# Gate logits from rounded weights and their remainder held side by side: one 16-column product a block in place of two of 8 columns

## The chip, the cores and the metric

The kernel runs on the 8 cores of one Trainium2 chip, two dies of four cores. Every core executes the same program on its own inputs: core `c` takes batch element `c // 4` and a quarter of its 4096 tokens, 1024 tokens in 8 tiles of 128. There is no traffic between cores. The metric is the device time of the slowest core, in microseconds (us).

## The reference, cut to what matters

One transformer layer on `x` of shape (2, 4096, 2048), fp32:

```
x = x + attention(layernorm(x)) @ Wo
x = x + ffn(layernorm(x))

ffn(h):
    logits = h @ gate_w                       # (.., 2048) @ (2048, 8)
    scale  = sum of the two largest of the 8 logits
    shared = square(relu(h @ up_w)) @ down_w  # 2048 -> 8192 -> 2048
    moe    = (h @ expert_weight) * scale      # 2048 -> 2048
    return layernorm(shared + moe) * ln_gamma + ln_beta
```

The change concerns the 8 logits of each token alone. They are computed to better than bf16: `h` is held as a bf16 part and a bf16 remainder, and so is `gate_w`, and of the four products three are summed (the product of the two remainders is left out).

## The kernel before, in words

Five programs run side by side, one an engine, joined by semaphores. The order of work on each is written out by hand.

**Stages of a core.** First (about 0 to 190 us of the span) all 4096 rows of `x` are normalized and projected into keys, values and queries. Then comes a narrow attention part for the six earlier query tiles. From about 244 to 392 us runs the wide loop, 35 steps `a` over 32 pairs of a head and a query tile (lines 822 to 862 on TensorE, 1078 to 1110 on VectorE). Each step does scores, softmax, transposes of the probabilities and values for its pairs; woven into it, a quarter of a token tile's output projection (`output_projection`, L553), the residual and its statistics (`residual`, L947 and L950), the second norm (`rounded` L962, `second_norm` L937), and once in four steps the gate of one tile. Then come the expert product (L607, 4 column blocks by 8 tiles, to about 511 us), the up and down products of the feed-forward part (L898, L918, to about 1395 us), and the last norm and output.

**The gate of a tile.** `rounded` writes the normalized rows as bf16 (`xn2b`), `second_norm` as fp32 (`xn2f`); GpSimd subtracts them into the remainder `xn2lob` (L505), and DMA transposes of the sync queue turn both (L398, L405) into `xn2Tv` and `xloT`. `gate(tt)` (L565) then issues on TensorE, for each of the 16 blocks of 128 features, a product of `xn2Tv` with `wgh` and one with `wgl` (L574), 8 columns each, and after that 16 products of `xloT` with `wgh` (L577), all into the same 8 columns of PSUM. The 128x128 block of tokens is the stationary operand, so each of the 48 products has its own weight load.

**Its reader.** `top_two(tt)` (L968) on VectorE takes the eight values sorted straight out of PSUM (`max`, L973), waits for its own result, and adds the first two (L975) into the column that `expert_out` on ScalarE uses as a scale. In step `a = 11 + 4 tt` TensorE's order is: scores, transposes of the probabilities, `gate(tt)`, output projection, further transposes, values. VectorE's order in that step is: maximum over the scores (L1085), `top_two(tt)`, reciprocal of the softmax sum (L1095), the diagonal of reciprocals (L1099), then the residual, which reads the output projection. The diagonal is needed by TensorE's transposes of the next step. Tiles 0 to 5 have their gate inside the loop; `gate(6)` follows it (L864), and `gate(7)` stands between expert products (L884).

**The gate weights.** `wgf` holds the fp32 gate weights; ScalarE rounds them into `wgh` (L1288), VectorE subtracts into `wgl` (L1061), both once, near 195 and 212 us.

**Memory.** The small tensors `wgh`, `wgl` and `stat` (one column of 4 bytes for each statistic) are allocated ahead of `arena`, which holds all large buffers.

Of the kernel before, what the change touches and what calls it, by code (L numbers as in the profile page):

```python
# [7 lines left out]
F32 = mybir.dt.float32  # L8
BF16 = mybir.dt.bfloat16
U8 = mybir.dt.uint8  # L10
AF = mybir.ActivationFunctionType
AX = mybir.AxisListType
# [8 lines left out]
KD = 16  # L21
# [128 lines left out]
def build_program():  # L150
# [13 lines left out]
    out = nc.dram_tensor("out", [TQ, D], F32, kind="ExternalOutput").ap()  # L164
    x1sp = nc.dram_tensor("x1sp", [TQ, D], F32, kind="Internal").ap()

    with ExitStack() as stack:
        sem = lambda name: stack.enter_context(nc.semaphore(name))

        def own(name, n, dt):  # L170
            return stack.enter_context(nc.sbuf_tensor(name, [128, n], dt))
# [4 lines left out]
        tabs = misc[:, 2 * NTR * KINDS:2 * NTR * KINDS + 4 * 768].bitcast(F32)  # L176
        qtc_v, qts_v, ktc_v, kts_v = tabs[:, 0:128], tabs[:, 128:384], tabs[:, 384:512], tabs[:, 512:768]
        nmk, vsc, lsb, sv16 = own("nmk", 6 * NKEY, F32), own("vsc", 1, F32), own("lsb", H, F32), own("sv16", H, F32)
        wgf, wgh, wgl = own("wgf", KD * 8, F32), own("wgh", KD * 8, BF16), own("wgl", KD * 8, BF16)
        stat = own("stat", 200, F32)  # L180
        ARN = 196 * 1024
        arena = own("arena", ARN, U8)
        PSA = stack.enter_context(nc.psum_tensor("PSA", [128, 4096], F32))
# [6 lines left out]
        def pv(c0, n, p0=0, p1=128):  # L190
            return PSA[p0:p1, c0:c0 + n]
# [37 lines left out]
        xn2Tv = av(64, KD * 1024, BF16).rearrange("p (k c) -> p k c", k=KD)  # L229
        xloT = misc[:, 0:2 * KD * 128].bitcast(BF16).rearrange("p (k c) -> p k c", k=KD)  # L230
# [11 lines left out]
        hb += [av(WUO[(HB + 4) % NWU] + 2 * i, 1024, BF16) for i in range(2)]  # L242
        hb += [av(WUO[(HB + 5) % NWU], 1024, BF16)]
        hblk = lambda m: hv[:, m % 8, :] if m < HB else hb[m - HB]
        wghv = wgh.rearrange("p (k c) -> p k c", k=KD)
        wglv = wgl.rearrange("p (k c) -> p k c", k=KD)

        def col(c, n=1):
            return stat[:, c:c + n]
# [3 lines left out]
        rs_c = lambda i: 64 + i % 4  # L253
        ng_c = lambda i: 68 + i % 4
        nm_c = lambda i: 72 + i % 4
        TOP, GATE = 180, 188

        d_c, d_em, d_w, d_tab, d_nm, d_wg = sem("d_const"), sem("d_emat"), sem("d_pool"), sem("d_tab"), sem("d_nmask"), sem("d_wg")
        d_wq, d_wkv, d_wo, d_wm = sem("d_wq"), sem("d_wkv"), sem("d_wo"), sem("d_wmask")
# [9 lines left out]
        s_eps, s_zero, s_wgh, s_wgl, s_sv = sem("s_eps"), sem("s_zero"), sem("s_wgh"), sem("s_wgl"), sem("s_sv")  # L269
# [17 lines left out]
        s_wo, s_x1, s_xn2b, s_lo, s_x1b = sem("s_wo"), sem("s_x1"), sem("s_xn2b"), sem("s_lo"), sem("s_x1b")  # L287
        s_gtr, s_gt, s_gl, s_top, s_gate = (sem("s_gtr"), sem("s_gt"), sem("s_gl"), sem("s_top"),
                                            sem("s_gate"))
        s_we, s_y0, s_up, s_h, s_hs, s_dn, s_y = (sem("s_we"), sem("s_y0"), sem("s_up"), sem("s_h"),  # L290
                                                  sem("s_hs"), sem("s_dn"), sem("s_y"))
        s_yn, s_yg, s_z, s_od, s_op = sem("s_yn"), sem("s_yg"), sem("s_z"), sem("s_out_dve"), sem("s_out_pool")
# [65 lines left out]
        gcol = lambda tt: 2560 + 128 if tt < NSIDE - 1 else 3584  # L358
# [183 lines left out]
        def tensor_program(e):  # L542
# [22 lines left out]
            def gate(tt):  # L565

                if tt < NSIDE:
                    e.wait_ge(d_xh, 16 * (tt + 1))
                    e.wait_ge(d_xl, 16 * (tt + 1))
                else:  # L570
                    e.wait_ge(s_gt, 8)
                for k in range(KD):
                    for w_ in (wghv, wglv):
                        e.matmul(pv(gcol(tt), 8), xn2Tv[:, k, 128 * tt:128 * (tt + 1)], w_[:, k, :],  # L574
                                 start=(k == 0 and w_ is wghv), stop=False)
                for k in range(KD):
                    op = e.matmul(pv(gcol(tt), 8), xloT[:, k, :], wghv[:, k, :], start=False, stop=(k == KD - 1))  # L577
                op.then_inc(s_gl)

            def probability_transposes(n, g):  # L580
# [143 lines left out]
            for s in range(NSTEP):  # L724
# [29 lines left out]
                if s == PPSTEP:  # L754
# [3 lines left out]
                    for k in range(KD):  # L758
                        e.matmul(pv(0, 256, 0, NPOOL), XP[:, k, 0, :], wkvb[:, k, 256:512],
                                 start=(k == 0), stop=(k == KD - 1))  # L760
                    for k in range(KD):
                        op = e.matmul(pv(256, NPOOL), wkvb[:, k, 0:128], XP[:, k, 0, :],
                                      start=(k == 0), stop=(k == KD - 1))
                    op.then_inc(s_pp)
                    e.wait_ge(s_sw, 2)
                    for cs in range(2):
                        for k in range(KD):
                            w_ = wkvb[:, k, 128:256] if cs == 0 else wsw[:, k].rearrange("p j t i -> p (j t i)")
                            for h in range(2):
                                op = e.matmul(pv(512 * (1 + h), 8 * NPOOL), w_,  # L770
                                              XP[:, k, 1 + 16 * h + cs:1 + 16 * h + cs + 15:2, :],
                                              start=(cs == 0 and k == 0), stop=(cs == 1 and k == KD - 1))
# [11 lines left out]
            for m in range(LKEY):  # L784
                e.matmul(pv(3072, 256, 0, PKEY), ematb[:, 64:128], V2v[:, m, :], start=(m == 0), stop=False)
            e.matmul(pv(3072, 256, 0, PKEY), ematb[0:NPOOL, 0:64], V2v[0:NPOOL, 8, :],
                     start=False, stop=True).then_inc(s_vm)
# [34 lines left out]
            for a in range(NWS):  # L822
# [14 lines left out]
                tt, seg = side(a, 0)  # L837
# [8 lines left out]
                if 0 <= a - 3 < NW and (a - 3) % 2 == 1:  # L846
# [7 lines left out]
                    for kt in range(wloc(n) + 1):  # L854
                        sz, vt = (NPOOL, 8) if kt == wloc(n) else (128, kt)
                        for half in range(2):
                            kvh = 2 * (m // 4) + half
                            op = e.matmul(pv(2560, 128, 64 * half, 64 * half + 64),
                                          V2v[0:sz, vt, 64 * kvh:64 * kvh + 64],
                                          PTs[(n - 1 + half) % 3][0:sz, 128 * kt:128 * kt + 128],  # L860
                                          start=(kt == 0), stop=(kt == wloc(n)))
# [28 lines left out]
            for g in range(NG):  # L890
                for m in range(8 * g, 8 * g + 8):
# [3 lines left out]
                    for seg in range(2):  # L895
                        pb = 2 * (m % 2) + seg
                        for k in range(KD):
                            op = e.matmul(pv(512 * pb, 512), wub[m % NWU][:, k, :],  # L898
                                          xn2Tv[:, k, 512 * seg:512 * (seg + 1)],
                                          start=(k == 0), stop=(k == KD - 1))  # L900
# [6 lines left out]
                for tt in range(NQT):  # L907
                    for c in range(4):
# [5 lines left out]
                        for p in parts:  # L914
                            for k in range(8):
                                if tt == 0 and c == 0:
                                    e.wait_ge(s_hs, 8 * p + k + 1)
                                op = e.matmul(pv(512 * (4 + c), 512), hblk(8 * p + k)[:, 128 * tt:128 * (tt + 1)],  # L918
                                              wdb[p % 2][:, k, 512 * c:512 * (c + 1)],
                                              start=(p == parts[0] and k == 0), stop=(p == g and k == 7))  # L920
# [3 lines left out]
        def vector_program(e):  # L924
# [43 lines left out]
            def top_two(tt):  # L968

                e.wait_ge(s_gl, tt + 1)  # L970
                if tt >= 1:
                    e.wait_ge(s_gate, tt)
                e.max(col(TOP, 8), pv(gcol(tt), 8)).then_inc(s_top)  # L973
                e.wait_ge(s_top, tt + 1)
                e.tensor_reduce(out=col(GATE + tt), in_=col(TOP, 2), axis=AX.X, op=ALU.add).then_inc(s_gate)  # L975

# [17 lines left out]
            for s in range(NSTEP + 1):  # L994
# [25 lines left out]
                if s == PPSTEP + 1:  # L1020
# [4 lines left out]
                        out=kall.rearrange("p (h i c) -> p h i c", h=2, i=8),  # L1025
                        in0=pv(512, 1024).rearrange("p (h x) -> p h x", h=2)[:, :, 0:8 * NPOOL]
                            .rearrange("p h (i c) -> p h i c", i=8),
                        in1=ocm[:].rearrange("p (h i) -> p h i", h=2).unsqueeze(3).broadcast_to([128, 2, 8, NPOOL]),
                        op=ALU.mult).then_inc(s_kp)
                    e.wait_ge(s_kp, 1)  # L1030
                    e.tensor_reduce(out=kgeo[:], in_=kall.rearrange("p (i c) -> p c i", i=16), axis=AX.X,
                                    op=ALU.add).then_inc(s_kp)
# [6 lines left out]
            for a in range(6 + 1):  # L1039
                if a == 1:  # L1040
                    queries(6, 1, 2)
                if a < 6:
                    u = a
                    nx = col(84 + 16 * (u % 2), 16)
                    e.wait_ge(s_ns, u + 1)
                    if u >= 2:
                        e.wait_ge(s_np, u - 1)
                    e.tensor_tensor(
                        out=sN[u], in0=pv(0, 1024).rearrange("p (h c) -> p h c", h=H)[:, :, 0:nk(u)],
                        in1=nmk[:, NKEY * u:NKEY * u + nk(u)].unsqueeze(1).broadcast_to([128, H, nk(u)]),  # L1050
                        op=ALU.min).then_inc(s_na)
                    e.wait_ge(s_na, u + 1)
                    e.tensor_reduce(out=nx, in_=sN[u], axis=AX.X, op=ALU.max).then_inc(s_nx)
                    e.wait_ge(s_nx, u + 1)
                    e.tensor_tensor(out=sN[u], in0=sN[u], in1=nx.unsqueeze(2).broadcast_to([128, H, nk(u)]),
                                    op=ALU.subtract).then_inc(s_nb)
                if a == 0:
                    queries(6, 0, 3)
                    e.wait_ge(d_wg, 16)
                    e.wait_ge(s_wgh, 1)  # L1060
                    e.tensor_tensor(out=wgl[:], in0=wgf[:], in1=wgh[:], op=ALU.subtract).then_inc(s_wgl)  # L1061
                if a >= 1:
                    u = a - 1
                    P = PN[u][:, :, 0:nk(u)]
                    tot, rec = col(116 + 16 * (u % 2), 16), col(148 + 16 * (u % 2), 16)
                    e.wait_ge(s_np, u + 1)
                    e.tensor_reduce(out=tot, in_=P, axis=AX.X, op=ALU.add).then_inc(s_nsum)
                    e.wait_ge(s_nsum, u + 1)
                    e.reciprocal(rec, tot).then_inc(s_nr)
                    e.wait_ge(s_nr, u + 1)  # L1070
                    e.tensor_tensor(out=P, in0=P, in1=rec.unsqueeze(2).broadcast_to([128, H, nk(u)]),
                                    op=ALU.mult).then_inc(s_nn)
                if a == 3:
                    queries(7, 0, 3)
                if a == 5:
                    queries(7, 1, 2)

            for a in range(NWS):
# [8 lines left out]
                tt, seg = side(a, 11)  # L1087
# [13 lines left out]
                tt, seg = side(a, 4)  # L1101
# [6 lines left out]
                tt, seg = side(a, 0)  # L1108
# [51 lines left out]
            tt = NQT - 1  # L1160
# [14 lines left out]
        def scalar_program(e):  # L1175
# [109 lines left out]
                        e.copy(out=KT2[p0:p0 + 32, j // 2, LW:LW + NPOOL], in_=pv(256, NPOOL, 32 * j, 32 * j + 32)  # L1285
                               ).then_inc(s_ks)
            e.wait_ge(d_wg, 16)
            e.copy(out=wgh[:], in_=wgf[:]).then_inc(s_wgh)  # L1288
            e.wait_ge(s_pz, 3)
            def narrow_exp(u):  # L1290

# [125 lines left out]
```

## Time and profile before

| | us |
|---|---|
| three runs | 1415.41, 1419.38, 1652.45 |
| their median | 1419.38 |
| the profiled execution | 1413.33 |
| span of its slowest core (core 2) | 1411.8 |
| spans of all cores | 1398.1 to 1411.8 |
| TensorE busy | 1290.7 (91%) |
| VectorE busy | 498.6 (35%) |
| ScalarE busy | 324.1 (23%) |
| GpSimd busy | 233.9 (17%) |

The span runs from the first to the last instruction of a core. Busy time of TensorE counts from a product's start to its modelled end, and products overlap, so the pace of a row of products is read from their start times. In the profile, PE is TensorE, PEld its weight loads, DVE VectorE, ACT ScalarE, POOL GpSimd and SP the sync engine with its DMA queue. PEclk is the granted TensorE clock, 1.00 being 2.4 GHz and 0.50 1.2 GHz.

### The profile page before, as it was taken

The numbers are of one execution on the slowest core, as the hardware profiler recorded it, in microseconds if no ns is written. First come the engines' busy times: TensorE is split into PE (matmuls) and PEld (weight loads), VectorE is DVE, ScalarE is ACT, GpSimd is POOL, SyncE is SP. The second block draws the span as 40 slices with busy tenths as digits, with TensorE's granted clock in tenths as the row PEclk, the third lists the DMA queues.
The fourth block names the chain that finished last, engine by engine and source line by source line (L and its number), as shares of the span: only waits on it lengthen the run. The fifth ranks groups of instructions, "written<-read, shape, count | busy, mean of one in ns | idle before, by whom it ended". The sixth has DMA issues, their size and how long they took to land.

```text
span 1411.8 us, 19471 instructions; the slowest of 8 cores (1398.1 to 1411.8 us)
## 1 busy us (share of the span) xinstructions
PE 1290.7 (91%) x7209; PEld 609.7 (43%) x7209; DVE 498.6 (35%) x861; ACT 324.1 (23%) x606; POOL 233.9 (17%) x193
## 2 busy tenths in 40 slices
PE   1259886999899999999999999999999999999996
PEld 1135443344544444444444444444444444444443
DVE  6549827778520000320330230241131132002445
ACT  4548835446521111001001001001100100110211
POOL 1114312244430000000000000000000000000663
PEclk9999998999799999999999999999999999999998
DMA  9998419677489648129109309408606804833234
GB/s 237 274 226 275 155 20 207 141 212 181 118 131 168 104 67 155 18 39 169 31 17 169 55 0 153 86 0 127 112 1 100 139 1 74 150 60 120 90 134 164
DMA packets 73771, 165.14 MB, mean 117 GB/s; under 512 B 34512, under 2 KB 45392, under 8 KB 65360
## 3 DMA queue, kind: packets, MB, share of 16 engines
q0 software_dynamic: 31696, 86.72, 38.2%
q1 hardware_dynamic: 41984, 77.18, 17.5%
q8 instruction: 60, 0.98, 0.3%
q14 instruction: 31, 0.25, 0.1%
HBM read 226.49 MB, written 16.78 MB: 172 GB/s over the span
## 4 chain that ended last, share of the span: by engine, by line
PE 78%; DMA 12%; DVE 3%; issue 3%; ACT 2%; POOL 2%; DVEq 0%; ACTq 0%; SPq 0%; POOLq 0%
PE PSA L918 30%; PE PSA L898 29%; PE PSA L607 6%; PE PSA L632 5%; DMA arena<-xb 3%; PE PSA L553 3%; DMA arena<-wo 3%; DMA arena<-we 2%; DMA arena<-wu 2%; DMA arena<-wq 2%; PE PSA L625 1%; PE PSA L770 1%; DVE arena L1085 1%; POOL arena L502 1%; DVE arena L937 1%
## 5 line engine op out<-in xcount | busy, mean ns | idle before, releaser
L898 PE MATMUL PSA<-arena 128*128 128x512 bf16 x2048 | 443.3, 379 | 1.6 <-ACT arena L1208 1.1
L918 PE MATMUL PSA<-arena 128*128 128x512 bf16 x1952 | 428.6, 379 | 3.6 <-DVE arena L1120 3.6
L898 PEld LDWEIGHTS PSA<-arena 128*128 128x128 bf16 x2048 | 200.2, 98 | 243.8 <-issue 2.9
L918 PEld LDWEIGHTS PSA<-arena 128*128 128x128 bf16 x1952 | 190.9, 98 | 235.0 <-issue 6.4
L1132 DVE TENSOR_TENSOR arena<-PSA,arena 128x512 f32<-128x512 f32 x224 | 154.9, 692 | 252.0 <-PE PSA L918 252.0
L1368 ACT ACTIVATE arena<-PSA 128x1024 bf16<-128x1024 f32 x61 | 62.5, 1024 | 697.2 <-PE PSA L898 697.2
L1120 DVE TENSOR_TENSOR arena<-arena 128x1024 bf16<-128x1024 bf16 x61 | 42.2, 692 | 480.4 <-ACT arena L1368 480.4
L632 PE MATMUL PSA<-arena 128*128 128x512 bf16 x384 | 101.1, 394 | 16.2 <-DMA arena<-wq 14.0
L607 PE MATMUL PSA<-arena 128*128 128x512 bf16 x512 | 111.3, 379 | 1.5 <-DMA arena<-we 1.5
L531 POOL DMA_DIRECT2D arena<-wu x59 | 31.3, 530 | 374.5 <-PE PSA L898 374.5
L931 DVE BATCH_NORM_STATS2 stat<-arena 128x6 f32<-128x512 f32 x128 | 78.9, 679 | 24.4 <-DMA arena<-xb 24.3
L607 PEld LDWEIGHTS PSA<-arena 128*128 128x128 bf16 x512 | 49.9, 98 | 61.4 <-issue 1.9
L553 PE MATMUL PSA<-arena 128*128 128x512 bf16 x256 | 68.2, 417 | 3.3 <-DMA arena<-wo 3.3
L525 POOL DMA_DIRECT2D arena<-wd x7 | 6.2, 890 | 389.7 <-PE PSA L918 333.6
L619 PE MATMUL PSA<-misc,arena 128*128 128x66 bf16 x384 | 26.2, 213 | 31.8 <-DMA misc<-pool 19.1
L632 PEld LDWEIGHTS PSA<-arena 128*128 128x128 bf16 x384 | 34.0, 101 | 45.5 <-issue 22.0
L502 POOL TENSOR_TENSOR arena<-arena 128x2048 f32<-128x2048 f32 x8 | 36.2, 4526 | 80.1 <-DVE arena L937 80.1
L625 PE MATMUL PSA<-identb,arena 128*128 128x128 bf16 x224 | 23.1, 237 | 26.6 <-ACT arena L1264 26.6
L1180 ACT ACTIVATE stat<-stat 128x1 f32<-128x1 f32 x48 | 14.6, 303 | 137.3 <-DVE stat L1153 89.6
L536 POOL TENSOR_TENSOR arena<-arena 128x2048 f32<-128x2048 f32 x7 | 31.6, 4512 | 80.7 <-ACT arena L1379 80.7
L1208 ACT ACTIVATE arena<-PSA,stat 128x512 f32<-128x512 f32 x32 | 22.0, 687 | 89.9 <-PE PSA L607 89.9
L1264 ACT CAST arena<-PSA 128x330 bf16<-128x330 f32 (+1 forms) x72 | 36.9, 591 | 17.6 <-PE PSA L619 17.5
(130 smaller groups left out, 880.1 us busy)
## 6 DMA issues: line engine op xcount, KB each, us to landing
arena<-xb SPq DMA_DIRECT2D x40, 1024.0 KB, 9.0
arena<-wu POOLq DMA_DIRECT2D x64, 512.0 KB, 12.3
arena<-wd POOLq DMA_DIRECT2D x8, 4096.0 KB, 30.3
arena<-we POOLq DMA_DIRECT2D x4, 2048.0 KB, 25.4
x1sp<-arena SPq DMA_DIRECT2D x8, 1024.0 KB, 4.2
arena<-x1sp SPq DMA_DIRECT2D x8, 1024.0 KB, 6.9
out<-arena SPq DMA_DIRECT2D x7, 1024.0 KB, 4.8
arena<-wq POOLq DMA_DIRECT2D x8, 512.0 KB, 14.8
```

Source lines behind the costliest of these rows:

```text
L502: e.tensor_tensor(out=xqt[tt % 3], in0=xqt[tt % 3], in1=betv, op=ALU.add).then_inc(s_x1b)
L553: op = e.matmul(pv(512 * bank, 512), OTv[:, k, 128 * tt:128 * (tt + 1)], wov[:, k, 512 * seg:512 * (seg + 1)], start=(k == 0), stop=(k == 7))
L607: op = e.matmul(pv(512 * (i % 4), 512), xn2Tv[:, k, 128 * tt:128 * (tt + 1)], web[c % 2][:, k, :], start=(k == 0), stop=(k == KD - 1))
L625: op = e.matmul(pv(512 * (G % 4) + 128 * i, 128), x[:, 128 * (k0 + i):128 * (k0 + i + 1)], identb[:], start=True, stop=True)
L632: op = e.matmul(pv(512 * bank, 512), xnT[xslot(t)][:, k, :], w[:, k, cols], start=(k == 0), stop=(k == KD - 1))
L898: op = e.matmul(pv(512 * pb, 512), wub[m % NWU][:, k, :], xn2Tv[:, k, 512 * seg:512 * (seg + 1)], start=(k == 0), stop=(k == KD - 1))
L918: op = e.matmul(pv(512 * (4 + c), 512), hblk(8 * p + k)[:, 128 * tt:128 * (tt + 1)], wdb[p % 2][:, k, 512 * c:512 * (c + 1)], start=(p == ...
L931: e.bn_stats(col(bn + 6 * s, 6), part(s)).then_inc(s_bn)
L1120: e.tensor_tensor(out=hblk(m), in0=hblk(m), in1=hblk(m), op=ALU.mult).then_inc(s_hs)
L1132: e.tensor_tensor(out=yv[:, tt, cs], in0=pv(512 * (4 + c), 512), in1=yv[:, tt, cs], op=ALU.add).then_inc(s_y)
L1264: e.copy(out=XP[:, k0:k0 + n, :, 2 * ORDER[t]:2 * ORDER[t] + 2], in_=pv(512 * (G % 4), KINDS * n).rearrange("p (k n c) -> p k n c", k=n, c ...
L1368: e.activation(out=hblk(m), in_=pv(1024 * (m % 2), 1024), func=AF.Relu).then_inc(s_h)
```

## The change

`wgh` and `wgl` become one tensor `wg2` with 16 columns a block: columns 0 to 7 the rounded weights, 8 to 15 the remainder. One product of 16 columns takes the place of two of 8; its two halves go to 16 columns of PSUM. The remainder of the tokens is multiplied with the first half as before. VectorE adds the two halves into eight new columns of `stat` and takes the maximum from there. `stat` grows by four columns.

```
-        wgf, wgh, wgl = own("wgf", KD * 8, F32), own("wgh", KD * 8, BF16), own("wgl", KD * 8, BF16)
-        stat = own("stat", 200, F32)
+        wgf, wg2 = own("wgf", KD * 8, F32), own("wg2", KD * 16, BF16)
+        stat = own("stat", 204, F32)
...
-        TOP, GATE = 180, 188
+        TOP, GATE, LOGIT = 180, 188, 196
...
                 for k in range(KD):
-                    for w_ in (wghv, wglv):
-                        e.matmul(pv(gcol(tt), 8), xn2Tv[:, k, 128 * tt:128 * (tt + 1)], w_[:, k, :],
-                                 start=(k == 0 and w_ is wghv), stop=False)
+                    e.matmul(pv(gcol(tt), 16), xn2Tv[:, k, 128 * tt:128 * (tt + 1)], wg2v[:, k, :],
+                             start=(k == 0), stop=False)
                 for k in range(KD):
-                    op = e.matmul(pv(gcol(tt), 8), xloT[:, k, :], wghv[:, k, :], start=False, stop=(k == KD - 1))
+                    op = e.matmul(pv(gcol(tt), 8), xloT[:, k, :], wg2v[:, k, 0:8], start=False, stop=(k == KD - 1))
...
-                e.max(col(TOP, 8), pv(gcol(tt), 8)).then_inc(s_top)
+                e.tensor_reduce(out=col(LOGIT, 8), in_=pv(gcol(tt), 16).rearrange("p (h c) -> p c h", h=2),
+                                axis=AX.X, op=ALU.add).then_inc(s_lg)
+                e.wait_ge(s_lg, tt + 1)
+                e.max(col(TOP, 8), col(LOGIT, 8)).then_inc(s_top)
...
-                    e.tensor_tensor(out=wgl[:], in0=wgf[:], in1=wgh[:], op=ALU.subtract).then_inc(s_wgl)
+                    e.tensor_tensor(out=wg2v[:, :, 8:16], in0=wgfv, in1=wg2v[:, :, 0:8],
+                                    op=ALU.subtract).then_inc(s_wgl)
...
-            e.copy(out=wgh[:], in_=wgf[:]).then_inc(s_wgh)
+            e.copy(out=wg2v[:, :, 0:8], in_=wgfv).then_inc(s_wgh)
```

## Rows read from the trace of the kernel before

**Rows 1.** The page's chain that ended last: shares of the span by engine.

```profile
PE 78%; DMA 12%; DVE 3%; issue 3%; ACT 2%; POOL 2%; DVEq 0%; ACTq 0%; SPq 0%; POOLq 0%
```

**Rows 2.** Chain of waits from 180 to 440 us: start us, us, what.

```profile
287.13 0.95 PE PSA L574 x32
288.08 0.41 PE PSA L577 x16
288.49 3.37 PE PSA L553 x8
...
305.26 3.30 PE PSA L553 x8
...
324.14 1.75 PE PSA L553 x8
...
417.93 0.79 PE PSA L574 x32
```

**Rows 3.** Groups by line and shape: busy us, mean ns, idle us before, releaser.

```profile
L574 PE MATMUL PSA<-wgh,arena 128*128 128x8 bf16 x128 | 7.5, 167 | 0.5 <-DMA misc<-arena 0.3
...
L577 PE MATMUL PSA<-wgh,misc 128*128 128x8 bf16 x128 | 4.4, 167 | 0.0
...
L973 DVE MAX8 stat<-PSA 128x8 f32<-128x8 f32 x8 | 1.4, 174 | 31.9 <-PE PSA L577 31.9
...
L975 DVE TENSOR_REDUCE stat<-stat 128x1 f32<-128x2 f32 x8 | 1.2, 155 | 0.8
```

**Rows 4.** Timeline of TensorE, first and last of gate 0's 32 products: start, duration.

```profile
287.13 0.17 PE L574 MATMUL PSA<-wgh,arena 128*128 128x8 bf16 x1
...
287.92 0.17 PE L574 MATMUL PSA<-wgl,arena 128*128 128x8 bf16 x1
```

**Rows 5.** Timeline of TensorE, first and last of gate 6's 32 products.

```profile
382.53 0.17 PE L574 MATMUL PSA<-wgh,arena 128*128 128x8 bf16 x1 [0.30 <-DMA misc<-arena]
...
383.36 0.17 PE L574 MATMUL PSA<-wgl,arena 128*128 128x8 bf16 x1
```

**Rows 6.** Timeline near 193 us: 16 products of 48 columns and the next line.

```profile
193.37 0.58 PE L762 MATMUL PSA<-arena 128*128 128x48 bf16 x16
...
193.79 0.48 PE L770 MATMUL PSA<-arena 128*128 128x384 bf16 x2
```

**Rows 7.** Timeline of VectorE at gate 0: in brackets the idle time before.

```profile
288.60 0.17 DVE L973 MAX8 stat<-PSA 128x8 f32<-128x8 f32 x1 [0.37 <-PE PSA L577]
...
291.96 0.69 DVE L947 SCALAR_TENSOR_TENSOR arena<-PSA,arena 128x512 f32<-128x512 f32 x1 [1.85 <-PE PSA L553]
```

**Rows 8.** Timeline of VectorE at gate 2.

```profile
324.32 0.17 DVE L973 MAX8 stat<-PSA 128x8 f32<-128x8 f32 x1 [0.48 <-PE PSA L577]
324.60 0.15 DVE L975 TENSOR_REDUCE stat<-stat 128x1 f32<-128x2 f32 x1
...
326.00 0.69 DVE L947 SCALAR_TENSOR_TENSOR arena<-PSA,arena 128x512 f32<-128x512 f32 x1 [0.52 <-PE PSA L553]
```

**Rows 9.** Groups by line and shape: two other reductions of VectorE.

```profile
L1031 DVE TENSOR_REDUCE kgeo<-arena 128x48 f32<-128x768 f32 x1 | 1.5, 1461 | 0.1
...
L1053 DVE TENSOR_REDUCE stat<-arena 128x16 f32<-128x768 f32 x1 | 1.0, 953 | 0.1
```

**Rows 10.** Groups by line and shape: preparation of the gate weights.

```profile
L1288 ACT CAST wgh<-wgf 128x128 bf16<-128x128 f32 x1 | 0.3, 298 | 0.0
L1061 DVE TENSOR_TENSOR wgl<-wgf,wgh 128x128 bf16<-128x128 f32 x1 | 0.3, 279 | 0.0
```

**Rows 11.** Chain of waits: the transfer on it between the attention stages.

```profile
207.16 37.30 DMA arena<-wo
```

**Rows 12.** Stretches: PE, PEld, DVE, ACT, POOL busy us (count), PEclk, DMA share, GB/s.

```profile
288.00:292.00 4.00, 4.00 (x29) 1.46 (x25) 1.12 (x8) 0.85 (x2) 4.00 (x2) 0.57 0.80 295
...
309.00:366.00 57.00, 53.38 (x523) 26.93 (x522) 49.42 (x109) 34.82 (x79) 25.70 (x6) 1.00 0.72 177
```

**Rows 13.** Groups by line: the expert product and the transfer it waited for.

```profile
L607 PE MATMUL PSA<-arena 128*128 128x512 bf16 x512 | 111.3, 379 | 1.5 <-DMA arena<-we 1.5
```

More of the change, by code:

```diff
@@ L244, in build_program @@
         hblk = lambda m: hv[:, m % 8, :] if m < HB else hb[m - HB]
-        wghv = wgh.rearrange("p (k c) -> p k c", k=KD)
-        wglv = wgl.rearrange("p (k c) -> p k c", k=KD)
+        wg2v = wg2.rearrange("p (k c) -> p k c", k=KD)
+        wgfv = wgf.rearrange("p (k c) -> p k c", k=KD)
         def col(c, n=1):
@@ L289, in build_program @@
                                             sem("s_gate"))
+        s_lg = sem("s_logits")
         s_we, s_y0, s_up, s_h, s_hs, s_dn, s_y = (sem("s_we"), sem("s_y0"), sem("s_up"), sem("s_h"),
```

## The prediction

> **What bounds the kernel now.** I read the page's chain first, then the chain in time order over the stretch with the gates, then the groups by shape, then single timelines. The chain that ended last is TensorE for 78% of the span [rows 1], so TensorE's time counts where a gate lies on the chain. It does: the chain passes through the 32 products of L574 and the 16 of L577 in all eight gates, of which the first and last L574 pieces stand in [rows 2]. But the whole item is small: a gate is 0.95 + 0.41 = 1.36 us of the chain, eight of them some 11 us in 1412, and only a third of that is touched. About 2% (28 us) is what a measurement of this kernel can tell from no change, so no reading of these rows can move the verdict; the question is the sign and size of a few us.
>
> **TensorE's part.** Removed are 16 weight loads and 16 products in each gate, 128 of each in all. Their listed 167 ns each [rows 3] is latency, not pace. The pace is in the start times: in gate 0 the 32 products begin from 287.13 to 287.92 us, 31 steps of 25.5 ns [rows 4]. In gate 6, where TensorE runs in a half-clock stretch, the same 31 steps take 0.83 us, 26.8 ns each [rows 5]. What remains gets wider, 16 columns instead of 8. No row has that shape with a 128x128 weight block; the bound from below is that width is free, as pace hardly changes with the clock. From above it is the 48-column products of L762: 16 of them and the step to the next line take 193.79 - 193.37 = 0.42 us, 26.3 ns each [rows 6], so even three times the new width costs under 1 ns more. I take the middle, 0.4 ns on 128 products, 0.05 us. The sum: 7 gates x 16 x 25.5 ns = 2.86 us, plus 16 x 26.8 ns = 0.43 us, less 0.05: **3.2 us** off TensorE's row, 0.41 us a gate.
>
> Those 25.5 ns a pair stand against a rule. The Trainium skill, TensorE: Matmul & The Clock Gate, section "LDWEIGHTS (loading the stationary operand)", gives a load of 128 columns as columns / 1.2 ns, 107 ns; if loads were not overlapped, 128 pairs would be worth an estimated 13.7 us. The trace disagrees for this stream (25.5 ns a pair, load included), so that saving is not in the sum.
>
> **VectorE's part.** Added in each `top_two` is a reduction of 16 PSUM elements to 8, and a wait for its own result. The trace has no such form. From below: the two-element reduction of L975 at 155 ns; near it, the 8-element MAX8 out of PSUM at 174 ns [rows 3]. From above: strided reading costs extra. L1031 (stride of 48 elements) takes 1461 ns for 768 elements where the contiguous L1053 takes 953 [rows 9], 0.66 ns an element more, so 16 elements add 11 ns on top of some 8 for the longer row: 0.19 us. With its wait, one operation that another depends on costs from start to start 324.60 - 324.32 = 0.28 us [rows 8]. MAX8 now reads from SBUF and may drop towards 155 ns. I take +0.28 us a tile, 2.2 us in all; bounds 0.24 and 0.32.
>
> What hides it: in gates 2 to 5 VectorE sits idle 0.48 us before MAX8, waiting for TensorE's gate, and 0.52 us before the residual L947, waiting for the output projection behind the gate [rows 8]. With the gate 0.41 us shorter both releases come 0.41 us earlier. VectorE's own row is 0.41 - 0.28 = 0.13 us earlier at L947, the projection 0.41 us; of the 0.52 us, 0.24 is left, and TensorE still decides. In gate 0 the second idle time is 1.85 us [rows 7], more cover, because the projection there runs at the low clock. What is queued behind the new wait on VectorE (reciprocal, diagonal, residual) serves ScalarE's sum and TensorE's transposes of the following step, which come after the projection and the next scores. Gates 6 and 7 have VectorE idle: of the 31.9 us that it waits before eight MAX8 [rows 3], nearly all is theirs. So the 2.2 us cost **nothing** while that cover holds. If it is gone at gates 0 to 5 and VectorE's row decides, gate 0 gives min(0.41, 0.37) - 0.28 = 0.09 us instead of 0.41, the other five 0.13, 0.74 us together, and with gates 6 and 7 the whole gives about 1.6 us.
>
> **The rest.** Rounding and subtracting the weights (L1288 298 ns, L1061 279 ns [rows 10]) keep their element counts with pieces of 8. They lie at or after 195 us, ahead of the 37.3 us in which the chain is the transfer of `wo` [rows 11]; that hides them, and without it the bound is a doubling of both, 0.6 us. No DMA is added or moved, no queue reordered. PSUM columns 8 to 15 were free. `stat` grows by 16 bytes, so `arena` and every transfer into it start at another address; no row prices that. Below: nothing, or even a gain of the same size; above: with DMA on 12% of the chain, 169 us [rows 1], 1% of it is 1.7 us. I take nothing. Behind the gates the saving is carried on: expert weights are loaded on a signal of TensorE's own progress, and the 1.5 us that it waits for one [rows 13] moves with it. Sum: **-3.2 us**.
>
> **The rivals.**
>
> *VectorE takes over* (14%). As worked out, -1.6 us. For it: VectorE is busy 49.42 of 57 us in 309 to 366 [rows 12]; against it the idle times of [rows 7, 8].
>
> *The clock comes back* (15%). Directly behind gate 0 the granted clock falls, 0.57 over the 4 us from 288, against 1.00 in 309 to 366 [rows 12]. The eight products of L553 take 3.37 us there and, behind gate 1, 3.30 us, which shows the low clock too, against 1.75 at gate 2 [rows 2]: 1.6 us lost each. What TensorE did before the fall includes the gate's tiny products. If the shorter gate keeps the clock up in both, another 3.1 us go (VectorE's row then decides 0.1 of it): -6.3 us.
>
> *The clock falls more often, and the kernel is slower* (14%). Shifting every gate by some tenths and thinning TensorE's work between waits could bring the fall to gates 2, 3, 4 and 5, where the clock is now 1.00. Price 1.6 us each at the projection behind them; from two such falls on the gain is gone, with four it is -3.2 + 6.4 = **+3.2 us**. Against it: in 309 to 366 TensorE is busy 53.38 of 57 us [rows 12], and the change takes 1.6 us of that away in four places. The Trainium skill, same page, section "What's actually happening", says that the low clock is the default and activity lifts it; by that rule less work cannot help the clock, which favours this rival over the last one, while the trace only shows that both levels occur within the same loop.
>
> *It doesn't do what it says* (5%): 16 columns are paced at twice 8. Then TensorE saves nothing, and of VectorE's 0.28 us the 0.52 us cover hides all: 0 us. [Rows 6] speaks against it.
>
> **The numbers.** My forecast, -3.2 us, has 52%. Against the profiled execution, 1413.3 us, it gives 1410.1; the rivals give 1411.7, 1407.0, 1416.5 and 1413.3. The median of the three runs is 1419.38, 6 us over the profiled one, and pulled up by a run of 1652; the two others, 1415.4 and 1419.4, average 1417.4, 4.1 us above the profiled time. A median of new runs should stand like these two: 1410.1 + 4.1 = **1414.2**. Range: from 1407.0 less 2 us of scatter (the two runs stand 2 us each side of their mean) = 1405, to 1419.4 + 3.2 + 2 = 1424.6, so 1405 to 1424; it takes in all cases, the address's bound and the scatter. All cases lie within 7 us, a quarter of 2%: within 2% 97%, faster 1.5%, slower 1.5% for what no row tells of.
>
> **What would show it.** Right: L574 with 128 products, 16 starts in about 0.40 us and L577 beginning 0.41 us after the first; a new reduction near 190 ns on VectorE and MAX8 0.28 us behind it; the idle time before MAX8 still above zero at gates 2 to 5 and the idle time before L947 down from 0.52 to about 0.24; the chain still through the gates with L574 pieces near 0.5 us; gate 7 beginning about 2.9 us ahead of 417.93 [rows 2]. Wrong: 16 starts spread over 0.8 us; no idle time before L947; PEclk below 1 at gates 2 to 5 or back to 1 at 288 and 305; a longer stage before 244 us, which would point to the moved addresses.

## The result

The changed kernel takes 1413.27 us in the median of 18 runs (lowest 1409.61), the kernel before 1418.95 us in 18 runs (lowest 1415.24). The ratio is **0.9966, interval [0.9956, 0.9976]**, so 4.8 us less, between 3.4 and 6.2. Runs far above the rest (1522 and 1648 us among them) are left out of the ratio on both sides. The predicted 1414.2 us is 0.9 us above the median, and the predicted range holds it; the predicted difference of -3.2 us lies just outside the interval, on its small side.

From the page of the kernel after (slowest core: core 7): busy time by engine, and the chain that ended last by engine, the latter against [rows 1].

```profile
PE 1286.7 (91%) x7081; PEld 606.7 (43%) x7081; DVE 500.1 (35%) x869; ACT 324.3 (23%) x606; POOL 233.9 (17%) x193
...
PE 79%; DMA 10%; DVE 3%; issue 3%; ACT 2%; POOL 2%; DVEq 0%; ACTq 0%; SPq 0%; POOLq 0%
```

TensorE has 7081 products instead of 7209, the 128 that were to go, and VectorE 8 instructions more. The limit is the same engine. The groups of the gate, by line and shape (busy us, mean ns, idle us before), against [rows 3]:

```profile
L574 PE MATMUL PSA<-wg,arena 128*128 128x16 bf16 x128 | 4.5, 171 | 0.8 <-DMA misc<-arena 0.6
...
L973 DVE TENSOR_REDUCE stat<-PSA 128x8 f32<-128x16 f32 x8 | 1.4, 174 | 29.4 <-PE PSA L577 29.2
L976 DVE MAX8 stat<-stat 128x8 f32<-128x8 f32 x8 | 1.4, 170 | 0.8
```

The new reduction takes 174 ns; MAX8 out of SBUF takes 170 where it took 174 out of PSUM. The pace of the wider products is in the timeline of TensorE at gate 0, merged here (start, time from the first start to the last end):

```profile
293.47 0.55 PE L574 MATMUL PSA<-wg,arena 128*128 128x16 bf16 x16
```

Taking off one product's latency of 0.17 us leaves 0.38 us for 15 steps, 25.3 ns each: 16 columns cost what 8 did [rows 4]. The chain of waits of the kernel after, at gates 0, 1 and 2 (start, us, what):

```profile
293.48 0.54 PE PSA L574 x16
294.02 0.40 PE PSA L577 x16
294.42 1.76 PE PSA L554 x8
...
309.18 1.76 PE PSA L554 x8
...
326.12 1.75 PE PSA L554 x8
```

Two things are to be seen. A gate is 0.94 us instead of 1.36. And the output projection behind gates 0 and 1 takes 1.76 us, where [rows 2] have 3.37 and 3.30. The stretches of this core (busy us of PE, PEld, DVE, ACT, POOL, then PEclk, DMA share, GB/s) say why, against [rows 12]:

```profile
293.00:297.00 4.00, 4.00 (x51) 2.17 (x51) 3.13 (x11) 1.71 (x5) 4.00 (x2) 1.00 0.78 253
297.00:309.00 12.00, 11.63 (x104) 5.62 (x103) 10.95 (x26) 6.16 (x18) 5.80 (x2) 1.00 0.88 206
309.00:366.00 57.00, 53.54 (x483) 25.94 (x479) 50.37 (x119) 34.43 (x77) 30.00 (x8) 1.00 0.74 192
```

The granted clock does not fall behind gates 0 to 4 of this core. VectorE at gate 2 of the same core (idle time before in brackets), against [rows 8]:

```profile
326.30 0.17 DVE L973 TENSOR_REDUCE stat<-PSA 128x8 f32<-128x16 f32 x1
...
326.57 0.17 DVE L976 MAX8 stat<-stat 128x8 f32<-128x8 f32 x1
326.85 0.15 DVE L978 TENSOR_REDUCE stat<-stat 128x1 f32<-128x2 f32 x1
...
327.98 0.69 DVE L947 SCALAR_TENSOR_TENSOR arena<-PSA,arena 128x512 f32<-128x512 f32 x1 [0.25 <-PE PSA L554]
```

MAX8 comes 0.27 us behind the reduction, and the idle time before the residual is down from 0.52 to 0.25 us. The idle time before the search, 0.48 us in [rows 8], is 0.07 us now, which is 0.41 less. At gate 0 of the same core less is left before the residual:

```profile
296.07 0.08 DVE L1103 DVE_READ_ACCUMULATOR arena<-identb,stat 128x1 f32 x1
296.27 0.69 DVE L947 SCALAR_TENSOR_TENSOR arena<-PSA,arena 128x512 f32<-128x512 f32 x1
```

The residual starts 0.12 us after the operation before it ends, where [rows 7] had 1.85 us.

**Where the time went, by stage.** The two profiled spans are nearly equal (1411.8 and 1411.7 us), because the stages ahead of the loop took longer in this execution: the loop's first output projection begins at 252.81 us on core 7, where the kernel before has it at 244.7 on core 2. From there to the first expert product (L607) it is 141.0 us against 147.7. From here on I call this stretch the loop time and give its median over the 8 cores of a profile: 146.4 us before, 140.4 after. And I count falls: how often, over the 8 cores and gates 0 to 4, the granted clock drops to 0.50 within 2.5 us of a gate's first product. Before it is 13 (five cores have two), after it is 1. These counts take in every low stretch between the loop's beginning and gate 4. They leave out two others that the kernel before and the changed kernel share: the clock is low as the loop begins, and again around gates 5 and 6. That last stretch, before (core 2) and after (core 7):

```profile
366.00:388.00 22.00, 18.43 (x206) 11.38 (x207) 7.62 (x24) 10.06 (x24) 8.55 (x2) 0.53 0.42 98
...
366.00:390.00 24.00, 19.54 (x188) 11.66 (x188) 10.01 (x28) 11.42 (x28) 8.54 (x2) 0.57 0.39 97
```

### The profile page after: what moved, and what is told of

It reads as the page before. It is cut to its first block, busy times and chain, and to the rows that moved or that the text cites. A ratio compares the mean times of both kernels' runs of the same rounds, so it can differ in the third digit from the quotient of the medians.

```text
span 1411.7 us, 19231 instructions; the slowest of 8 cores (1402.1 to 1411.7 us)
## 1 busy us (share of the span) xinstructions
PE 1286.7 (91%) x7081; PEld 606.7 (43%) x7081; DVE 500.1 (35%) x869; ACT 324.3 (23%) x606; POOL 233.9 (17%) x193
## 3 DMA queue, kind: packets, MB, share of 16 engines
q1 hardware_dynamic: 41984, 77.18, 17.4%
## 4 chain that ended last, share of the span: by engine, by line
PE 79%; DMA 10%; DVE 3%; issue 3%; ACT 2%; POOL 2%; DVEq 0%; ACTq 0%; SPq 0%; POOLq 0%
PE PSA L918 30%; PE PSA L898 29%; PE PSA L607 8%; PE PSA L632 5%; DMA arena<-xb 3%; DMA arena<-wo 3%; PE PSA L554 2%; DMA arena<-wu 2%; DMA arena<-wq 2%; PE PSA L770 1%; PE PSA L625 1%; POOL arena L503 1%; DVE arena L937 1%; DVE arena L947 1%; DVE arena L1089 1%
## 5 line engine op out<-in xcount | busy, mean ns | idle before, releaser
L607 PE MATMUL PSA<-arena 128*128 128x512 bf16 x512 | 111.2, 379 | 0.0
L607 PEld LDWEIGHTS PSA<-arena 128*128 128x128 bf16 x512 | 49.9, 98 | 59.7
## 6 DMA issues: line engine op xcount, KB each, us to landing
arena<-wq POOLq DMA_DIRECT2D x8, 512.0 KB, 15.2
```

What stands on the lines that cost most here:

```text
L607: op = e.matmul(pv(512 * (i % 4), 512), xn2Tv[:, k, 128 * tt:128 * (tt + 1)], web[c % 2][:, k, :], start=(k == 0), stop=(k == KD - 1))
```

## The experiments

All ratios are against the kernel before, from runs on the same chip. Differences in us are the ratio less 1, times 1418. A fall is one behind gates 0 to 4, as counted above.

| run | small products in a gate | ratio, interval | us | falls, 8 cores | loop, us |
|---|---|---|---|---|---|
| before | 48 | | | 13 | 146.4 |
| changed | 32 | 0.9966 [0.9956, 0.9976] | -4.8 | 1 | 140.4 |
| e1 addresses only | 48 | 0.9998 [0.9981, 1.0015] | -0.3 | 8 | 144.3 |
| e2 old addresses | 32 | 0.9966 [0.9951, 0.9981] | -4.8 | 2 | 140.6 |
| e3 VectorE's part | 48 | 1.0005 [0.9990, 1.0021] | +0.7 | 11 | 144.4 |
| e4 TensorE's part | 32 | 0.9975 [0.9957, 0.9993] | -3.5 | 3 | 141.4 |
| e5 two dense products more | 32 | 0.9978 [0.9963, 0.9993] | -3.1 | 4 | 142.2 |
| e6 64 small products | 64 | 1.0042 [1.0024, 1.0061] | +6.0 | 19 | 148.8 |
| e7 gate behind | 48 | 0.9946 [0.9927, 0.9965] | -7.7 | 0 | 138.1 |
| e8 gate behind | 32 | 0.9939 [0.9924, 0.9955] | -8.6 | 0 | 138.9 |
| e9 search behind | 32 | 0.9992 [0.9977, 1.0008] | -1.1 | 3 | 143.9 |
| e10 e8 without the sum | 32 | 0.9953 [0.9937, 0.9970] | -6.7 | 0 | 137.6 |
| e11 changed again | 32 | 0.9971 [0.9954, 0.9988] | -4.1 | 0 | 140.3 |
| e12 e8 again | 32 | 0.9951 [0.9935, 0.9968] | -6.9 | 0 | 138.5 |

### The addresses

```
-        stat = own("stat", 200, F32)
+        stat = own("stat", 204, F32)
```

> The kernel before with four more columns in stat and nothing else, so that arena and all transfers into it stand at the changed kernel's addresses. Theory A (the gain of 4.8 us is the shorter gate, and the granted clock that no longer falls behind it): no change, within 1 us of the kernel before, and TensorE's L770 begins near 191 to 194 us as before. Theory B (the addresses move the time of the front stage, where L770 began 4 us later in the changed kernel's profile): 2 to 4 us slower, L770 at 195 us or later on every core; the gate change alone would then be worth 7 us or more. Theory C (the addresses gave the gain): 3 to 5 us faster.

Measured: no difference, 0.9998 [0.9981, 1.0015]; L770 began between 193.5 and 198.8 us over the cores. And the other way round, the changed kernel at the old addresses:

```
-        stat = own("stat", 204, F32)
+        stat = own("stat", 200, F32)
...
-                e.tensor_reduce(out=col(LOGIT, 8), ...
+                e.tensor_reduce(out=wgf[:, 0:8], ...
...
-                e.max(col(TOP, 8), col(LOGIT, 8)).then_inc(s_top)
+                e.max(col(TOP, 8), wgf[:, 0:8]).then_inc(s_top)
```

> The changed kernel with the eight summed logits written into the idle fp32 gate weights instead of new columns of stat, so that arena stays where it was before. Theory A: 4.8 us faster than before, like the changed kernel (3.4 to 6.2). Theory B: 7 to 8 us faster. Theory C: within 1 us of the kernel before.

Measured: 4.8 us faster, the same as the changed kernel; L770 began between 193.2 and 200.3 us. Theories B and C fall. The later L770 in the changed kernel's profile comes at either address, and without the change too: e7, with the old products at the old addresses, has it between 193.5 and 200.2 us. So it belongs to the execution.

### One part at a time

VectorE's part alone (made from e2):

```
-                    e.matmul(pv(gcol(tt), 16), xn2Tv[...], wg2v[:, k, :], start=(k == 0), stop=False)
+                    for h_ in range(2):
+                        e.matmul(pv(gcol(tt) + 8 * h_, 8), xn2Tv[...],
+                                 wg2v[:, k, 8 * h_:8 * h_ + 8], start=(k == 0 and h_ == 0), stop=False)
```

> The VectorE part alone, at the old addresses: still two products of 8 columns a block, but into the two halves, which VectorE adds. 0.28 us more on VectorE in each gate. If the idle time before the residual covers it, as predicted: 0 us (within 1). If VectorE decides in the loop: up to 1.7 us slower for the six gates in it. Theory A adds that the clock still falls behind gates 0 and 1 on most cores, as the gate is as long as before.

Measured: 1.0005 [0.9990, 1.0021], and 11 falls. The timeline of VectorE in e3 at gate 2 (core 2) shows the cover:

```profile
320.28 0.17 DVE L974 TENSOR_REDUCE wgf<-PSA 128x8 f32<-128x16 f32 x1 [0.47 <-PE PSA L578]
320.56 0.17 DVE L977 MAX8 stat<-wgf 128x8 f32<-128x8 f32 x1
...
321.96 0.69 DVE L948 SCALAR_TENSOR_TENSOR arena<-PSA,arena 128x512 f32<-128x512 f32 x1 [0.25 <-PE PSA L554]
```

With the gate as long as before, VectorE still waits 0.47 us ahead of it; the reduction's 0.28 us come out of the 0.52 us before the residual [rows 8], and 0.25 are left. The part costs nothing that can be measured (the interval allows up to 3.0 us).

TensorE's part alone (made from e2; it leaves the remainder of the gate weights out of the logits):

```
-                e.tensor_reduce(out=wgf[:, 0:8], ...).then_inc(s_lg)
-                e.wait_ge(s_lg, tt + 1)
-                e.max(col(TOP, 8), wgf[:, 0:8]).then_inc(s_top)
+                e.max(col(TOP, 8), pv(gcol(tt), 8)).then_inc(s_top)
```

> The TensorE part alone, at the old addresses: one product of 16 columns a block, and the maximum read straight from the first eight, so the remainder of the weights is left out of the logits. By the sum 3.2 us faster; by theory A 4.8 us, like the whole change, with no more than two clock falls behind gates 0 to 5 over all eight cores; if VectorE's part costs something in the whole change, this is up to 1.7 us faster still.

Measured: 3.5 us faster (1.0 to 6.1), 3 falls where at most 2 were expected, and loop steps equal to the changed kernel's (16.9 to 17.0 us from gate to gate). So the gain is TensorE's, as far as these intervals tell, and they show nothing that the reduction takes of it.

### Is it the small products, or the length of a step?

Falls separate the kernels with 48 small products (13, 8, 11: 1.3 a core) from those with 32 (1, 2, 3: 0.25 a core). That could still be a coincidence of the shorter step. e5 makes the step long again with dense work, e6 makes the gate longer with small work.

```
 # e5, from the changed kernel, behind gates 0 to 4
+                for _ in range(more):
+                    e.matmul(pv(512 * bank, 512), OTv[:, 0, 128 * tt:128 * (tt + 1)],
+                             wov[:, 0, 512 * seg:512 * (seg + 1)], start=True, stop=True)
                 for k in range(8):
```

> The changed kernel, with two more 128x512 products behind gates 0 to 4: the first product of the output projection is issued three times into the same place, some 0.43 us, so these steps are as long again as before the change (17.3 to 17.4 us from gate to gate without a fall, against 16.9 to 17.0), but with 32 small products in a gate, not 48. Theory F (the granted clock falls because of the time that TensorE spends on small products in a row): few falls behind gates 0 to 4, at most 3 over the eight cores as with 32 products so far, and a time 2.1 us above the changed kernel, 2 to 3 us below the kernel before. Theory P (the length of a step decides where a fall hits): 8 to 13 falls over eight cores as before the change, and a time within 1.5 us of the kernel before.

Measured: 3.1 us faster than before (1.0 to 5.2), so 1.7 us above the changed kernel, and 4 falls. Steps without a fall are 17.4 us, as intended. Theory F had at most 3 falls and 2.1 us, theory P 8 to 13 falls and a time within 1.5 us of before. The time alone can't part them, as its interval reaches down to 1.0 us; the count is nearer to F, one fall off. The two added products are dense work themselves, right where the falls begin, so e5 changes more than the length; e9 below has long steps without them. One of the falls, on core 0 behind gate 1, whose first product starts at 294.8 us:

```profile
292.00:296.00 4.00, 3.64 (x55) 2.10 (x54) 3.69 (x11) 1.74 (x5) 4.00 (x2) 0.99 0.78 188
296.00:300.00 4.00, 4.00 (x11) 1.17 (x9) 1.22 (x7) 0.85 (x2) 3.87 (x1) 0.59 0.63 262
```

e6 issues the 16 products of the token remainder twice, so that this remainder counts double in the logits.

```
 # e6, from the kernel before
-                for k in range(KD):
-                    op = e.matmul(pv(gcol(tt), 8), xloT[:, k, :], wghv[:, k, :], ...
+                for k in range(2 * KD):
+                    op = e.matmul(pv(gcol(tt), 8), xloT[:, k % KD, :], wghv[:, k % KD, :], ...
```

> The kernel before with 64 small products in a gate instead of 48: the 16 of the token remainder are issued twice, so the remainder counts double in the logits. 0.41 us more in each of eight gates, 3.3 us by the pace alone. Theory F: more falls than the 8 to 13 over eight cores seen with 48, about 1.5 us each, so 4 to 7 us slower. Theory P: falls as often as before or at other gates, 3.3 us slower.

Measured: 6.0 us slower (3.4 to 8.7) and 19 falls, 2.4 a core. The pace alone gives 3.3 us, 1.0 more fall a core at 1.5 to 1.6 us another 1.6, 4.9 together, inside the interval. With 32, 48 and 64 small products the falls are 0.2, 1.3 and 2.4 a core. e5 lies at 0.5, so the length or place of a step may have a share; on these small counts the larger share is the small work's.

### The gate behind the output projection

In all these falls the gate follows scores and short transposes, and the eight dense products come behind it. e7 and e8 move it behind them, the search for the two largest with it.

```
 # tensor_program
-                gt, gs = side(a, 11)
-                if gs == 0:
-                    e.wait_ge(s_wov, (a - 3) // 2)
-                    gate(gt)
                 tt, seg = side(a, 0)
...
                     output_projection(tt, seg, 6 + seg % 2)
+                gt, gs = side(a, 11)
+                if gs == 0:
+                    e.wait_ge(s_wov, (a - 3) // 2)
+                    gate(gt)
...
 # vector_program
-                tt, seg = side(a, 11)
-                if seg == 0:
-                    top_two(tt)
...
                     residual(tt, seg, 6 + seg % 2)
+                tt, seg = side(a, 11)
+                if seg == 0:
+                    top_two(tt)
```

> The kernel before with the gate's 48 products moved behind the output projection of the same step on TensorE, and the search for the two largest moved behind the residual on VectorE. The small products are then preceded by eight dense ones. Theory F, if what counts is the small work together with the sparse work just ahead of it: falls nearly gone (under 3 over eight cores), 1.5 to 2.5 us faster than before. VectorE no longer waits for the gate ahead of the diagonal, which can give up to 0.4 us a gate in the steps that it decides. If falls stay at 8 or more, the place in the step does not matter and the time is within 1 us of before.

Measured: 7.7 us faster than before (5.0 to 10.4), far more than expected, with no fall behind gates 0 to 4 on any core. The low stretch around gates 5 and 6 is still there (a mean granted clock of 0.60 on core 6 from 365 to 385 us). The kernel with the old two products, reordered, is at least as fast as the changed one. Steps from gate to gate are 16.5 to 16.6 us, 0.8 less than before. Core 6, its slowest, over gate 0 (first product at 290.2 us) and over gates 2 and 3:

```profile
290.00:294.00 4.00, 4.00 (x64) 2.54 (x63) 3.35 (x13) 2.28 (x7) 3.71 (x1) 1.00 0.65 262
...
309.00:355.00 46.00, 44.71 (x437) 22.84 (x435) 41.38 (x92) 30.07 (x64) 23.78 (x6) 1.00 0.80 196
```

> The changed kernel with the same reordering. With the last few falls gone too, and VectorE's waits shorter, 0 to 1.5 us faster than the changed kernel (5 to 6.5 us faster than before). If the added reduction, now behind the residual, delays the next step's maximum over the scores, which was not in VectorE's way before: up to 1.7 us slower than the changed kernel.

> The changed kernel with gate and search both moved behind, once more: 8.7 us faster than before (6.4 to 10.8), steps of 16.7 us, no fall behind gates 0 to 4.

Measured: 8.6 us faster than before (6.4 to 10.8), and 6.9 (4.5 to 9.2) when repeated, again with no fall behind gates 0 to 4. Steps are 16.7 us, **longer** than the 16.5 to 16.6 of e7 with its 16 products more. VectorE's timeline in e8 at gate 2 (core 2) suggests what decides now:

```profile
318.84 0.69 DVE L947 SCALAR_TENSOR_TENSOR arena<-PSA,arena 128x512 f32<-128x512 f32 x1 [0.18 <-PE PSA L554]
...
320.62 0.16 DVE L973 TENSOR_REDUCE stat<-PSA 128x8 f32<-128x16 f32 x1
320.88 0.17 DVE L976 MAX8 stat<-stat 128x8 f32<-128x8 f32 x1
321.15 0.15 DVE L978 TENSOR_REDUCE stat<-stat 128x1 f32<-128x2 f32 x1
321.34 1.28 DVE L1089 TENSOR_SCALAR_CACHE_REDUCE arena<-PSA 128x1072 f32<-128x1072 f32 x1
```

There is no idle time before the reduction, and the next maximum over the scores, for which TensorE's next scores wait, stands straight behind the search. So the reduction should now be in the way. e10 takes it out of e8 (the same edits as in e4, the old addresses included, so the weights' remainder is left out of the logits):

> The reordered kernel with 32 products, without VectorE's reduction, so that the remainder of the weights is left out. If VectorE sets the pace of the reordered loop, the 16.7 us from gate to gate go back to the 16.5 of the reordered kernel with 48 products, and TensorE's shorter gate shows nothing there: over six gates about 1.2 us faster than the reordered kernel with the sum. If the pace is TensorE's: steps of 16.3 or less.

Measured: steps of 16.4 us, 0.3 less than with the reduction, which is its 0.28 us in full, so the reduction was in the way; 6.7 us faster than before (4.3 to 8.9), which the runs can't tell from e12's 6.9. Against e7's 16.5 to 16.6, the 16 products fewer are worth 0.1 to 0.2 us there, so some of the pace is TensorE's too. In the reordered kernel the change gains 0.15 us of TensorE and loses 0.28 of VectorE in a step.

e9 asks which of the two moves counts; it moves only VectorE's search:

```
 # from the changed kernel, vector_program only
-                tt, seg = side(a, 11)
-                if seg == 0:
-                    top_two(tt)
...
                     residual(tt, seg, 6 + seg % 2)
+                tt, seg = side(a, 11)
+                if seg == 0:
+                    top_two(tt)
```

> The changed kernel with only VectorE's side of the reordering: the search for the two largest stands behind the residual, the 32 products stay ahead of the output projection on TensorE. Theory V (most of what the reordering won beyond the falls is that VectorE no longer waits for the gate ahead of reciprocal and diagonal): 16.7 us from gate to gate, as in the reordered kernel, against 17.0, and 2 to 4 us faster than the changed kernel. Theory T (it is TensorE's order that counts): steps of 17.0 us and no difference from the changed kernel.

Measured: steps of 17.7 us without a fall, longer than either theory had, and 0.9992 [0.9977, 1.0008], so most of the changed kernel's gain is given back. Both theories fall. VectorE at gate 2 of e9 (core 2):

```profile
333.04 0.69 DVE L947 SCALAR_TENSOR_TENSOR arena<-PSA,arena 128x512 f32<-128x512 f32 x1 [1.14 <-PE PSA L554]
...
334.81 0.16 DVE L973 TENSOR_REDUCE stat<-PSA 128x8 f32<-128x16 f32 x1
335.08 0.17 DVE L976 MAX8 stat<-stat 128x8 f32<-128x8 f32 x1
335.35 0.15 DVE L978 TENSOR_REDUCE stat<-stat 128x1 f32<-128x2 f32 x1
335.54 1.27 DVE L1089 TENSOR_SCALAR_CACHE_REDUCE arena<-PSA 128x1072 f32<-128x1072 f32 x1
```

VectorE waits 1.14 us for the projection, which still stands behind the gate, and has the search (0.73 us from 334.81 to 335.54) still to do when it could take the next scores. In the changed kernel's order the search fills that wait. So VectorE's move alone does not pay; with TensorE's (e8) it does, as the projection then ends early and VectorE has 0.18 us to wait instead of 1.14. TensorE's move alone was not run, so what each move is worth in e7 and e8 stays open.

e9 also bears on the length of a step: with 32 small products ahead, steps of 17.7 us, longer than the kernel before has, and no dense product added, it has 3 falls, not 8 to 13. One of them begins 0.2 us behind its gate's first product, the others 1.0.

### The changed kernel again

> The changed kernel once more, on the same chip as the others of this set: 4.8 us faster than before (3.4 to 6.2), no more than 3 falls behind gates 0 to 4 over eight cores.

Measured: 4.1 us faster (1.7 to 6.5), no fall behind gates 0 to 4, loop 140.3 us. The best version here is the reordered one: e7, e8 and e12 take 1410.79, 1410.69 and 1410.24 us in the median, against 1413.27 and 1414.12 for the changed kernel. The medians and the loop times (138.1, 138.9 and 138.5 against 140.4 and 140.3) say some 1.5 to 4 us; the intervals of e11 and e12 against the kernel before overlap, but the runs behind these two ratios, taken in the same set, average 1414.1 us (11 runs) and 1410.9 (9 runs): 3.2 us apart, with a standard error of 1.1. Between 48 and 32 small products in that order the runs decide nothing.

## Why the prediction was right or wrong

**The bound and the total.** The bound is right: the chain goes through the gates, and nothing reached 2%. That 1414.2 us came within 0.9 of the measured 1413.27 is in part luck: the 1417.4 us that it starts from is 1.5 under the measured 1418.95 of the kernel before, and the saving is 2.5 too small against the difference of the two medians.

**TensorE's term, -3.2 us.** Right in its size. The pace of the 16-column products is 25.3 ns; the middle I took was 0.4 ns above 25.5. Steps without a fall went from 17.3 or 17.4 us to 16.9 or 17.0 at gates 1 to 3, and from 15.2 to 14.8 at gate 0, as the 0.41 us foretold. The rival that 16 columns cost twice 8 is out. The Trainium skill, TensorE: Matmul & The Clock Gate, section "Wait — 56ns, not 53.3ns?", has starts no closer than about 25 ns however few the columns; the trace agrees, with 25 ns at 8 and at 16 columns. The load time of 107 ns that the Trainium skill gives on that page, weighed before, would have made this an estimated gain of 13.7 us; the measured one is 4.8.

**VectorE's term, nothing.** Right, and at gate 2 its working too: 0.27 us a tile where 0.28 was taken, 0.25 us of idle time left before the residual where 0.24 was worked out, and e3 at 1.0005. At gate 0 the working missed: the 1.85 us that it counted as cover came from the projection at the low clock, and with the clock kept up 0.12 us is left. That was still enough. The row that I bounded with [rows 9] came out at 174 ns, not 190. The rival in which VectorE takes over did not happen in this order of work; e8 and e10 show that it does in another, and that the cost is then the full 0.28 us.

**The rest, nothing.** Right for the addresses, which had no row: e1 and e2. The sign that I named for them, a longer stage ahead of the loop, did appear in the changed kernel's profile and does not come from the addresses: it is in profiles at the old ones as well (e2, e7).

**The clock, taken as unchanged.** This step failed. I set the sum at the clock of before and gave its return 15% and 6.3 us in all; the sign of being wrong that I named for it, PEclk back to 1 behind gates 0 and 1, is what came. The falls behind gates 0 and 1 were indeed gone on seven cores of eight. But the price of 3.1 us was that of one core with two falls, while the cores before had 13 falls together, 1.6 each, and the two further profiles with 48 products 1.2: on average 1.3 a core against 0.2 after. That is 1.1 x 1.6 = 1.8 us, and -3.2 - 1.8 = **-5.0 us** against the measured -4.8. This is an account of the average core, while the time is the slowest core's; over the runs behind the ratios the average core of e2 and e11 is 4.7 and 4.5 us shorter than before, which fits. The loop times say the same: 145.0 us in the mean of the three profiles with 48 products, 140.7 in the mean of the four with 32 (changed, e2, e4, e11), 4.3 less, and 0.4 of gate 7 behind the loop.

**More falls, the slower rival.** Wrong for this change, and on a wrong reading: I took less work on TensorE for something that can only bring the clock down. What the rows show ahead of these falls is the gate's small products: the falls begin 0.8 to 1.6 us behind a gate's first one in every profile with 48 or 32 products and both programs in the old order, and 0.8 to 2.3 us behind it with 64. More of the small products brought more falls (e6), fewer brought fewer. The Trainium skill, same page, section "What's actually happening", says that activity lifts the low clock. The runs do not contradict it, but my use of it did not hold: the changed kernel has 128 products fewer and 12 falls fewer. e7 has all the 48 and none of these falls, so where they stand counts at least as much as how many they are. e7 moves VectorE's search and shortens the steps as well, and no run takes these apart from the place of the products.

## What to carry to other kernels

A run of many products with few columns costs their pace, 25 ns each here whether 8 or 16 columns wide, and can cost the clock of the dense products behind it as well; joining such products is worth it, and moving them behind the dense ones, together with the operations that read them, was worth more. A cost that an idle time covers belongs to the order of work, not to the operation: the reduction was free ahead of the residual and cost its whole 0.28 us behind it. Moving one end of a hand-over without the other (e9) can be worse than moving neither.

## What the runs showed of the hardware that I had not expected

From the loop's first stretch at full clock up to gate 4, the low clock comes in a nearly fixed place of this program, 0.8 to 1.6 us behind the first of a gate's 48 or 32 small products (0.2 us in one fall of e9), and nowhere else: 32 such falls over 24 cores with 48 products in a gate, 6 over 32 cores with 32 in the changed kernel and its like (e2, e4, e11), 3 over 8 in e9, 19 over 8 cores with 64 (up to 2.3 us behind), none over 32 cores with the gate behind the projection. Around gates 5 and 6, at the loop's end, the clock is low for 10 to 24 us in all of these kernels, the reordered ones too. In the low stretch the same eight products take 3.3 to 3.4 us against 1.75. What in the products ahead brings it about is not settled by these runs: e5, with 32 small products in steps of the old length, had 4 falls over 8 cores, between the two groups, and the counts are small.
